# Two stacked attention blocks over 13 key tiles: weighted sums of two tiles issued together, layer 1's mask added in four 64x64 quarters, and the row-max parts moved in three transfers ahead of the loads

## The diff under test

The weighted sums of two tiles are issued together at every odd step from 3 on (`VALUES`), those of the last two tiles of a batch together in step 1 of the next body. In layer 1 a full tile's mask is written by four matmuls of 64 rows by 64 columns instead of two of 128 by 128; two of them read `mbiasX`, a copy of the transposed mask with its two halves of partitions exchanged, which ScalarE's DMA queue makes once per batch. The row-max parts go through a DRAM scratch `mscr`: one transfer out and two back, in place of eight. The first half's transpose comes at step 38 instead of 42, and its transfers are issued before the first half of the loads; layer 1's mask transposes move by a step.

```diff
+def value_times():
+    at = {tau: [tau - LAG - 1, tau - LAG] for tau in range(3, TAUS, 2)}
+    for g in range(1, GROUPS):
+        last = g * KT - 1
+        if last % 2 == 0:
+            at[last + LAG], at[last + LAG + 1] = [last], [last + 1]
+    return at
...
-AT_T = (35, 36, 37, 38, 39, 40)
-AT_MAX_A = 42
+AT_T = (35, 36, 37, 39, 40, 41)
+AT_MAX_A = 38
...
+            mbiasX = sb("mbiasX", [P, 2, KT - 1, S], BF16)
...
-        MAX_IN = 16 * HP
+        MAX_IN = 16 * 2
...
+            def mask_units(tau, bank_a, bank_b):
+                t = tau % KT
                 w = width(t)
...
+                for at in (0, 64):
+                    rows, across = slice(at, at + 64), slice(64 - at, 128 - at)
+                    nc.tensor.matmul(scores[bank_a][rows, :], ident_bf[rows, rows],
+                                     mbiasT[rows, par, t:t + 1, :].broadcast_to([64, 2, S]), start=True, stop=True)
+                    nc.tensor.matmul(scores[bank_b][across, :], ident_bf[rows, rows],
+                                     mbiasX[rows, par, t:t + 1, :].broadcast_to([64, 2, S]), start=True, stop=True)
...
-                if exp and tau >= LAG:
-                    if (tau - LAG) % KT == 0:
-                        pe.wait_ge(pv_free, (tau - LAG) // KT + 1)
-                    wait_evacuated(slot_of[tau - LAG])
-                    values(tau - LAG, par)
+                if exp and tau in VALUES:
+                    wait_evacuated(slot_of[VALUES[tau][-1]])
+                    for due in VALUES[tau]:
+                        if due % KT == 0:
+                            pe.wait_ge(pv_free, due // KT + 1)
+                        values(due, par)
...
+                    if b == KT:
+                        act.drain()
+                        act.dma_start(mbiasX[0:64, nxt], mbiasT[64:128, nxt, 0:KT - 1, :]).then_inc(mbias_crossed, 16)
+                        act.dma_start(mbiasX[64:128, nxt], mbiasT[0:64, nxt, 0:KT - 1, :]).then_inc(mbias_crossed, 16)
...
-            def put_maxima(of, half):
+            def stage_maxima(half):
                 sp.wait_ge(mrow_ready, 1)
                 sp.sem_inc(mrow_ready, -1)
+                sp.dma_start(mscr[half], mrow[:, :]).then_inc(max_staged, 16)
+
+            def place_maxima(of, half):
+                sp.wait_ge(max_staged, 16)
+                sp.sem_inc(max_staged, -16)
                 for j in range(2):
-                    for p in range(HP // 2):
-                        r = 3 * (j * (HP // 2) + p)
-                        sp.dma_start(qx[64 * j + MAX_ROW:64 * j + ROWS, of, 4 * half + p, :], mrow[r:r + 3, :])\
-                            .then_inc(max_in, 16)
+                    sp.dma_start(qx[64 * j + MAX_ROW:64 * j + ROWS, of, 4 * half:4 * half + 4, :],
+                                 mscr[half, 3 * j * (HP // 2):3 * (j + 1) * (HP // 2)]
+                                 .rearrange("(s p) q -> s p q", s=3)).then_inc(max_in, 16)
...
                 sp.dma_start(kscr[par].rearrange("s p c k -> (p c) s k"), kparts[:, :, :]).then_inc(staged, 16)
+            if exp and mx_on:
+                stage_maxima(0)
+                place_maxima(nxt, 0)
+            if prep:
                 sp.wait_ge(staged, 32)
...
                 load_parts(0)
...
-            if mx_on:
-                put_maxima(nxt, 0)
+            if mx_on and not exp:
+                stage_maxima(0)
+                place_maxima(nxt, 0)
```

More of the change, by code:

```diff
@@ L48 @@
 LAG = 2
-LAST = S2 - (KT - 1) * P
 KW = (401, 400, 400, 400)
@@ L54 @@
 NRM = HP * 2 * QT * 2
+def value_times():
[5 more added lines that the diff above has]
+    return at
+VALUES = value_times()
 def rowmax_slots():
@@ L147, in attention @@
         nm = sb("nm", [P, 2, QT, 2, HP // 2], F32)
-        nparts = sb("nparts", [P, QT, 2, HP // 2, 3], BF16)
+        nparts = sb("nparts", [P, QT, 2, 3, HP // 2], BF16)
         mrow = sb("mrow", [2 * 3 * HP // 2, S], BF16)
@@ L194, in attention @@
         parts_in = [[sem(f"parts_in{par}{half}") for half in range(2)] for par in range(2)]
+        max_staged = sem("max_staged")
         max_in = sem("max_in")
@@ L199, in attention @@
         mbias_free = sem("mbias_free")
+        mbias_crossed = sem("mbias_crossed")
         kf_ready = sem("kf_ready")
@@ L214, in attention @@
         mrow_ready = sem("mrow_ready")
-        kscr, qscr, bscr, keepscr = scratch
+        kscr, qscr, bscr, keepscr, mscr = scratch
         PARTS_IN = 16 * (4 * NPROD + (2 if first else 0))
-        MAX_IN = 16 * HP
+        MAX_IN = 16 * 2
         with nc.Block() as block:
@@ L315, in wait_evacuated @@
                 pe.wait_ge(evac, n + NSB + 1)
-            def mask_unit(u, bank):
-                t = u // 2 % KT
+            def mask_units(tau, bank_a, bank_b):
+                t = tau % KT
                 w = width(t)
-                nc.tensor.matmul(scores[bank][0:w, :], ident_bf[0:w, 0:w],
-                                 mbiasT[0:w, par, t:t + 1, :].broadcast_to([w, 2, S]), start=True, stop=True)
+                if w < P:
+                    for bank in (bank_a, bank_b):
+                        nc.tensor.matmul(scores[bank][0:w, :], ident_bf[0:w, 0:w],
+                                         mbiasT[0:w, par, t:t + 1, :].broadcast_to([w, 2, S]), start=True, stop=True)
+                    return
+                for at in (0, 64):
[4 more added lines that the diff above has]
+                                     mbiasX[rows, par, t:t + 1, :].broadcast_to([64, 2, S]), start=True, stop=True)
             def score_unit(u, bank):
@@ L343, in values @@
                                               start=(t == 0), stop=(t == KT - 1), skip_group_check=True)
-                        if j == 0 and pp == 0 and exp and tau in (HALF_TAU - 1 - LAG, TAUS - 1 - LAG) and of == par:
+                        if j == 0 and pp == 0 and tau in (HALF_TAU - LAG - 2, TAUS - LAG - 2):
                             mm.then_inc(half_done, 1)
@@ L374, in pe_body @@
                     if not first:
-                        mask_unit(2 * tau, bank_a)
+                        if tau == 0:
+                            pe.wait_ge(mbias_crossed, 32)
+                            pe.sem_inc(mbias_crossed, -32)
                         bank_b = slot()
-                        mask_unit(2 * tau + 1, bank_b)
+                        mask_units(tau, bank_a, bank_b)
                     score_unit(2 * tau, bank_a)
@@ L386, in pe_body @@
                     rowmax_slot(2 * tau + 1)
-                if epi and tau < LAG:
-                    pe.wait_ge(evac, 1 + 2 * tau)
-                    values(TAUS - LAG + tau, nxt)
-                if exp and tau >= LAG:
-                    if (tau - LAG) % KT == 0:
-                        pe.wait_ge(pv_free, (tau - LAG) // KT + 1)
-                    wait_evacuated(slot_of[tau - LAG])
-                    values(tau - LAG, par)
+                if epi and tau == LAG - 1:
+                    pe.wait_ge(evac, NSB)
+                    for last in range(TAUS - LAG, TAUS):
+                        values(last, nxt)
+                if exp and tau in VALUES:
[4 more added lines that the diff above has]
+                        values(due, par)
                 if epi and tau in AT_E:
@@ L409, in pe_body @@
                         mm = nc.tensor.transpose(scores_bf[bank][0:6 * HP // 2, qt * P:(qt + 1) * P],
-                                                 nparts[:, qt].rearrange("q j p s -> q (j p s)"), ident_bf[:, :])
+                                                 nparts[:, qt].rearrange("q j s p -> q (j s p)"), ident_bf[:, :])
                     mm.then_inc(filled, 1)
@@ L624, in split_maxima @@
                 rest = nm[:, half]
-                nc.gpsimd.tensor_copy(nparts[:, :, :, :, 0], rest)
+                nc.gpsimd.tensor_copy(nparts[:, :, :, 0, :], rest)
                 pool.drain()
-                nc.gpsimd.tensor_tensor(rest, rest, nparts[:, :, :, :, 0], ALU.subtract)
+                nc.gpsimd.tensor_tensor(rest, rest, nparts[:, :, :, 0, :], ALU.subtract)
                 pool.drain()
-                nc.gpsimd.tensor_copy(nparts[:, :, :, :, 1], rest)
+                nc.gpsimd.tensor_copy(nparts[:, :, :, 1, :], rest)
                 pool.drain()
-                nc.gpsimd.tensor_tensor(nparts[:, :, :, :, 2], rest, nparts[:, :, :, :, 1], ALU.subtract)\
+                nc.gpsimd.tensor_tensor(nparts[:, :, :, 2, :], rest, nparts[:, :, :, 1, :], ALU.subtract)\
                     .then_inc(nparts_ready, 1)
@@ L723, in sp_body @@
             if exp:
-                put_maxima(par, 1)
+                stage_maxima(1)
+                place_maxima(par, 1)
             if prep:
@@ L1338, in _ @@
                 nc.vector.tensor_copy(ident_bf[:, :], ident[:, :])
-        scratch = (kscr, qscr, bscr, keepscr)
+        mscr = nc.dram_tensor("max_parts", [2, 3 * HP, S], BF16, kind="Internal").ap()
+        scratch = (kscr, qscr, bscr, keepscr, mscr)
         with ExitStack() as both:
```

## The computation

```python
x = x + tanh(g_xattn[0]) * L0_xattn(layernorm(x), ctx, ctx, mask_BxS2)      # mask: 16 x 1601
x = x + tanh(g_ffn[0])   * L0_ffn(layernorm(x))
x = x + tanh(g_xattn[1]) * L1_xattn(ctx, ctx, layernorm(x), mask_Bx1xSxS2)  # mask: 16 x 1 x 256 x 1601
x = x + tanh(g_ffn[1])   * L1_ffn(layernorm(x))
# L1_xattn, per batch and head:
scores = einsum('nqhd,nkhd->nhqk', q, k)
scores = where(mask == 0, -1e10, scores)
attn   = softmax(scores / sqrt(8))          # over 1601 keys
out    = einsum('nhql,nlhd->nqhd', attn, v)
```

## The kernel as it stood

| | |
|---|---|
| time, median of 3 runs | 4015.37 us (3980.45 to 4030.85) |
| profiled execution: time, span | 4011.54 us, 4009.7 us |
| granted TensorE clock, mean of the span | 0.900 |
| busy share of the span: PE / DVE / ACT / POOL | 89% / 59% / 57% / 19% |
| PE busy: weighted sums L341, scores L329, row max L360, mask L320 | 1093.3, 1060.4, 1035.6, 524.6 us |
| ACT busy: exp L493 | 1810.2 us |

### Profiler output for the unedited kernel

The page is one execution under the profiler, slowest core; times in us unless marked ns, Lnnn a source line. Parts: engine busy times, 40 slices in busy tenths (PEclk is TensorE's granted clock), DMA queues, the critical chain, the costliest instruction groups (busy, mean ns, idle before and its releaser), DMA issues. The chain is left out here.

```text
span 4009.7 us, 79058 instructions
## 1 busy us (share of the span) xinstructions
PE 3552.4 (89%) x30112; PEld 1427.1 (36%) x30112; DVE 2370.6 (59%) x4263; ACT 2280.9 (57%) x4426; POOL 752.7 (19%) x675
## 2 busy tenths in 40 slices
PE   1699999988999997825999999999999999997999
PEld 0133333333333332501333333333333333334665
DVE  2577676776667773624565656555666656614555
ACT  0177676776677777601665656566666656672222
POOL 2112122111112110222222212212222222000000
PEclk7599798998889988955998989899999989998999
DMA  4432322333343320045143334333243433101000
GB/s 87 67 56 61 57 58 57 77 66 68 59 68 63 58 43 7 1 78 85 30 69 63 67 51 67 69 53 64 56 67 66 69 62 67 25 2 35 5 5 9
DMA packets 114443, 211.91 MB, mean 53 GB/s; under 512 B 18377, under 2 KB 64889, under 8 KB 114074
## 3 DMA queue, kind: packets, MB, share of 16 engines
q1 hardware_dynamic: 114074, 206.79, 28.8%
HBM read 157.78 MB, written 47.84 MB: 51 GB/s over the span
## 5 line engine op out<-in xcount | busy, mean ns | idle before, releaser
L493 ACT ACTIVATE probs<-a_scores 128x512 f32<-128x512 f32 (+1 forms) x3328 | 1810.2, 596 | 768.5 <-PE a_scores L329 729.7
L594 DVE CUSTOM_DVE_ANT_1 a_masked<-a_rowmax,a_mbias 128x802 bf16<-128x802 f32 x1024 | 1000.1, 993 | 757.1 <-PE a_rowmax L360 746.9
L589 DVE TENSOR_REDUCE a_mx<-a_rowmax 128x1 f32<-128x802 f32 x1024 | 980.9, 989 | 479.3 <-PE a_rowmax L360 472.3
L329 PE MATMUL a_scores<-qx,kx 52*128 52x256 bf16 (+1 forms) x6656 | 1060.4, 285 | 124.8 <-PEq L371 122.0
L360 PE MATMUL a_rowmax<-kx,qx 49*128 49x401 bf16 x4096 | 1035.6, 362 | 123.3 <-PEq L353 95.9
L341 PE MATMUL a_pv<-probs,vx 128*9 128x256 f32 (+1 forms) x13344 | 1093.3, 400 | 8.3 <-issue 7.6
L329 PEld LDWEIGHTS a_scores<-qx,kx 52*128 52x128 bf16 (+1 forms) x6656 | 398.5, 98 | 952.9 <-issue 554.7
L320 PE MATMUL a_scores<-a_mbiasT,ident_bf 128*128 128x512 bf16 (+1 forms) x1664 | 524.6, 394 | 62.3 <-PEq L371 49.4
L360 PEld LDWEIGHTS a_rowmax<-kx,qx 49*128 49x128 bf16 x4096 | 297.7, 98 | 236.1 <-issue 102.8
L341 PEld LDWEIGHTS a_pv<-probs,vx 128*9 128x9 f32 (+1 forms) x13344 | 200.1, 89 | 475.6 <-issue 353.3
L644 POOL TENSOR_SCALAR a_mbias<-a_mask_in 128x1601 bf16<-128x1601 int32 x32 | 180.2, 5631 | 506.1 <-POOLq L642 505.1
(11 more groups left out here) (133 smaller groups left out, 2117.0 us busy)
## 6 DMA issues: line engine op xcount, KB each, us to landing
kx<-key_parts SPq DMA_DIRECT2D x768, 100.1 KB
key_parts<-a_kparts SPq DMA_DIRECT2D x32, 1200.8 KB, 4.6
a_ctxT<-in_ctxT SPq DMA_DIRECT2D x32, 800.5 KB, 18.4
a_mask_in<-in_mask SPq DMA_DIRECT2D x16, 1601.0 KB, 22.3
qx<-query_parts SPq DMA_DIRECT2D x768, 16.0 KB
qx<-a_mrow SPq DMA_DIRECT2D x512, 1.5 KB
a_keep<-key_mask SPq DMA_DIRECT2D x16, 400.2 KB, 16.7
query_parts<-a_qparts SPq DMA_DIRECT2D x32, 192.0 KB, 2.1
```

The costliest lines, as they stand in the source:

```text
L329: mm = nc.tensor.matmul(scores[bank][0:w, pp * S:(pp + 1) * S], kx[at:at + ROWS, par, p, t * P:t * P + w], qx[at:at + ROWS, par, p, :], st ...
L493: nc.scalar.activation(probs[0:w, u % NPB, :], scores[bank][0:w, :], ACT.Exp, scale=SCALE)\
L589: nc.vector.tensor_reduce(mx[:, qt, j, p, half:half + 1], src, AX.XY, ALU.max)\
L594: nc.vector.tensor_tensor_reduce(masked[:, k % 2], src, over, 1.0, LOWEST, ALU.add, ALU.max, mx[:, qt, j, p, half:half + 1]).then_inc(rm_f ...
```

## Forecast, written ahead of the run

TensorE was taken to bound the kernel where the change acts. The terms summed as 4015 - 175 (quarters) - 50 - 25 (pairing, layers 1 and 0) + 40 (layer 1 loads) = 3805 us, range 3710 to 3910.

## On the chip

Change in run time: +4.4%.

The changed kernel takes 4229.85 us (median of 4 runs, 4166.38 to 4251.24) against 4016.91 us before (median of 4, 3980.45 to 4030.85). The ratio is 1.0445, with a 95% interval of 1.0291 to 1.0599: it is slower, where faster was forecast.

A forecast was written before the change was run, and what follows sets the result against it.

The forecast's parts named there:

- the 250 us of savings: Whole kernel: 175 us from the mask quarters, 50 us from pairing in layer 1, 25 us from pairing in layer 0.
- The quarters overlap, so a step loses 0.2 us: Layer 1 mask: four quarters overlap, saving one 512-column matmul, about 0.2 us a step; 175 us with half-clock stretches.
- The pairing saves 0.12 us a pair, 75 us in all: Weighted sums: one matmul shape change fewer, 0.12 us a pair; 50 us in layer 1, half counted, 25 us, in layer 0.
- The wait at a body's end passes from the maxima to the loads, and layer 0 stays as it was: Layer 0 body end: TensorE's 7.5 us wait moves to loads starting some 6 us later; nothing gained.
- Layer 1 loses 40 us at the bodies' ends, by a new wait of 2 to 4 us with some half clock behind it: Layer 1 body ends: loads, formerly far earlier, cause a new 2 to 4 us wait a batch plus half clock; 40 us lost.
- The strongest way to the other side: Layer 1 mask: quarters run as four 512-column matmuls, adding 0.4 us a step, 330 us, ending near 4290 us; slower given 0.04.

## Looking back

### Why the prediction was wrong

It forecast 3805 us, with 250 us saved by the quarters and the pairing and 40 us lost by the new order of the transfers, and the kernel takes 4229.85 us against 4016.91 us before. The main cause of the loss is that new order on SyncE's queue: the loads of the next keys are held back until the maxima of step 38 are placed, and then land after the next body has begun. With the old order alone put back, the changed kernel takes 4100.63 us, 129 us less by the medians (its ratio to the kernel before falls from 1.0445 to 1.0246, about 80 us); with the new order alone put into the kernel before, it takes 4239.12 us instead of 4007 us (+5.7%). In one profiled execution each, the four kernels with the old order take 87.2 to 90.0 us a body in layer 0, and the four with the new one 92.9 to 99.0 us.

That is the loss, and not the whole miss: of the 250 us of savings nothing is left either, since the changed kernel with the old order put back is still 2.5% slower than the kernel before. There the pairing eats the gain of the quarters in layer 1. With the pairing alone undone the changed kernel takes 4143.75 us, 86 us less by the medians; the ratios, 1.0350 and 1.0445, have intervals that overlap, so the size of this is less sure than that of the order. The steps in turn:

**The quarters overlap, so a step loses 0.2 us: right, and mis-sized in the sum.** The mask took 0.34 us instead of 0.54 us, and with the quarters alone a plain step takes 1.56 instead of 1.75 us. The Trainium skill, TensorEngine Tiling (Array Packing), Tiling Modes, gives four independent tiles for 64x64, and the trace agrees: the four start within 0.01 us. But the sum counted this as 175 us of the kernel's time, and the quarters alone brought 1.3%, about 53 us. In the profiled executions a body of layer 1 won 2.9 of 9.6 us, as TensorE idled 2.5 us more in it and the clock of layer 1 fell from 0.96 to 0.94; a body of layer 0, whose code is the same, differed by 2.8 us, so the split is no surer than that.

**The pairing saves 0.12 us a pair, 75 us in all: right for TensorE, wrong for the kernel.** Two separate sums took 1.10 us, a pair takes 0.98 us (the code makes 24 pairs a batch, not the 26 of the sum). But there are three score banks. The sums between two steps had been the time in which ScalarE (0.59 us an exp) emptied the banks for the next step. Without them the second step of a pair comes to its mask too early and waits 0.43 us, and behind the pair's 0.98 us ScalarE idles 0.90 us. So the saving became idle time: the pairing alone made the kernel no faster (0.8% slower, 0.0 to 1.6%). Beside the quarters it costs more, since those had freed just the time that it takes: two steps of 3.12 us became 3.49 us, as long as before the change, and TensorE waits 120 us in 13 bodies of layer 1 for ScalarE, against 31.5 us with the quarters alone. The Trainium skill, TensorEngine Tiling (Array Packing), Performance Considerations, says that tiling speeds up TensorE but not the emptying of PSUM, which may then be the bottleneck; the trace agrees (the 0.43 us). The prediction should have laid out two steps of layer 1 with the sums taken out from between them: it counted the whole saving there, and two steps with the pairing alone took 3.59 instead of 3.50 us. For layer 0 it had named ScalarE and VectorE and counted half, 25 us; a body there took 88.9 us with the pairing alone, between the 90.0 and 87.2 us of two kernels without it, so neither a gain nor a loss is shown.

**The wait at a body's end passes from the maxima to the loads, and layer 0 stays as it was: the mechanism was right, the size was not.** The loads were put 6 us later (measured: 7.0 us) and at about 20 us long (measured: 25 us from the first issue to TensorE's release). The wait did pass over, but it did not keep its length: TensorE's waits in 13 bodies of layer 0 went from 89 us at the maxima to 88 us at the loads, and 36 us more at the start of every second body. That makes a body of layer 0 4.5 us longer, 72 us in 16 bodies, where nothing was counted.

**Layer 1 loses 40 us at the bodies' ends, by a new wait of 2 to 4 us with some half clock behind it: right in kind, and too small.** There the loads had started 4.9 us after the store of the key parts, and now start 22 us after it, since the maxima of step 38 come later than the keys. The wait for the loads came in 5 of 13 bodies, 14.2 us in all. What grew more is the time at half clock, 1.2 of 2.4 GHz: at the end of one body from 2694 to 2721 us with a mean of 0.52, against 2563 to 2579 us and 0.51 before. In that body it came with two gaps of 3.2 and 2.7 us, some 14 us apart, and neither is the wait for the loads: the profile names nothing that ended the first, and the second stands at the start of a body. With the old order put back, a body of layer 1 took 114.3 instead of 119.8 us and its clock was 0.94 instead of 0.90, with only 1.5 us less of idle time: there the order costs clock rather than waiting, by which gaps is not shown. 5.5 us in 16 bodies are 88 us.

**The strongest way to the other side was taken to be quarters that run one after another.** That did not happen. (By the prediction's own terms it would have ended at 4310 us and not at 4290 us.) The way that did happen, late loads with half clock behind them, stood in the sum as 40 us, with no bound on it.

What stays open: the parts do not add up. Quarters and moved maxima should together cost 0.8% by the runs with one of them alone, and cost 3.5%. In the kernel that has both, TensorE waits 30 us for the loads in 13 bodies of layer 1, and the clock there is 0.90 against 0.93 and 0.94 with one part alone, which points to the shorter steps meeting loads that start no earlier, and to the mask's exchanged copy in flight at the same time; neither was tried by itself. Quarters and pairing without the moved maxima were not run either, so the 2.5% that remain with the old order are put down to the two by the waits alone. Layer 0's clock also differed between two kernels with the same code for it (0.85 and 0.87).

### What to carry to other kernels

Before a small urgent transfer is put ahead of a large one on the same queue, ask what the small one itself waits for: the large one inherits that wait, and its deadline counts as well. A saving on the busiest engine is worth something only if the buffers behind it are free in time: work that is bundled in one piece takes away the pauses in which the other engines emptied them. Price an idle gap of some microseconds on TensorE with the half-clock time behind it, and try the parts of a change one by one, since here the one that gained was hidden by the others.

### What the runs showed of the hardware that was not expected

A short stall costs twice. In the changed kernel, around the 9.77 us wait at 852 us of the span, windows of 4 us (columns as in the earlier trace rows) show the clock at 0.50, 1.2 of 2.4 GHz, from 846 to 862 us, nearly ten microseconds of them after the work had begun again:

```profile
842.00:846.00 4.00, 0.55 (x8) 0.11 (x2) 0.40 (x2) 0.83 (x2) 0.83 (x4) 0.90 0.56 66
846.00:850.00 4.00, 0.00 (x0) 0.00 (x0) 0.00 (x0) 0.00 (x0) 0.00 (x0) 0.50 0.53 67
850.00:854.00 4.00, 1.68 (x10) 0.84 (x10) 0.83 (x1) 0.40 (x1) 0.00 (x0) 0.50 0.54 78
854.00:858.00 4.00, 3.77 (x26) 1.10 (x28) 2.33 (x4) 1.72 (x5) 0.00 (x0) 0.50 1.01 168
858.00:862.00 4.00, 4.00 (x31) 1.40 (x29) 1.85 (x3) 2.24 (x5) 0.00 (x0) 0.50 1.01 130
862.00:866.00 4.00, 3.99 (x43) 2.03 (x40) 2.85 (x4) 2.85 (x7) 0.00 (x0) 0.96 0.52 78
```

A transfer of 12 KB through DRAM took 1.4 us from issue to the issue of its reader with the queue empty (825.09 to 826.49), and 15.9 us behind the loads of the second half and the next batch's inputs (2609.15 to 2625.01). The Trainium skill, DMA: Bandwidth & Descriptors, Queues, rings and completion order, says that an engine takes a ring's descriptors in order, and these rows agree.

With the maxima alone moved, TensorE waited 9.66 us at the start of some bodies, up to 739.18 us in one, though their maxima had been issued at 715.10 us, 24 us earlier:

```profile
715.10 0.56 SPq L710 DMA_DIRECT2D qx<-max_parts  x2
...
739.18 0.37 PE L342 MATMUL a_scores<-qx,kx 52*128 52x256 bf16 x1 [9.66 <-PEq L384]
```

One packet of the instruction queue moved in this wait, among the loads' packets. With the new order all waits at this place fall in every second body (six of 13, 2.85 to 9.66 us in this kernel), and the program's loop holds two bodies, so they stand where a new pass of the loop begins. Whether the wait is for instructions held up by the loads is a guess that fits this; it was not tried.
